# Adding the second set of gathered edge rows in the DMA instead of on GpSimd, in a four-layer graph network

### What is the reference?

```python
m = concatenate([x[src], x[dst], edge_attr], axis=1) @ W1 + b1   # W1: (2*512+64) x 512
m = mish(m) @ W2 + b2
m = mish(m)
agg = segment_sum(m, dst, 10000)
```

### What does the change do?

There is one set of gather tiles, `part`. The rows of `from_src` are gathered into it as before. Two tiles later than that gather, in the same step in which the index of tile t is staged and the source rows of tile t-1 are gathered, GpSimd issues the gather of `from_dst` for tile t-3 with `compute_op=ALU.add`, so that the DMA adds the rows onto those in SBUF. The addition on GpSimd is gone, and `first_z` waits for the second gather's landing.

```diff
-        part = [st.slots(st.sb, f"part{n}_", 4, [P, D]) for n in range(2)]
+        part = st.slots(st.sb, "part", 4, [P, D])
...
                 def gather(t, s):
-                    for n, table in enumerate((from_src, from_dst)):
-                        nc.gpsimd.indirect_dma_start(out=part[n][s][:, :], in_=table[:, :], out_offset=None,
-                                                     in_offset=bass.IndirectOffsetOnAxis(ap=idx[n][s][:, 0:1], axis=0))\
-                            .then_inc(gathered[n][s], 16)
+                    nc.gpsimd.indirect_dma_start(out=part[s][:, :], in_=from_src[:, :], out_offset=None,
+                                                 in_offset=bass.IndirectOffsetOnAxis(ap=idx[0][s][:, 0:1], axis=0))\
+                        .then_inc(gathered[0][s], 16)
+
+                def gather_onto(t, s):
+                    nc.gpsimd.indirect_dma_start(out=part[s][:, :], in_=from_dst[:, :], out_offset=None,
+                                                 in_offset=bass.IndirectOffsetOnAxis(ap=idx[1][s][:, 0:1], axis=0),
+                                                 compute_op=ALU.add).then_inc(gathered[1][s], 16)
 
                 def stage_and_gather(t, s):
                     wait(pool, staged, 2 * t)
                     wait(pool, first.z_made, t - 4)
+                    if not isinstance(t, int) or t > 2:
+                        wait(pool, gathered[0][(s - 3) % 4], landed(t - 3, (s - 3) % 4, 4))
                     for n, lst in enumerate(("src_list", "dst_list")):
                         wait(pool, gathered[n][s], landed(t, s, 4) - 16)
                         nc.gpsimd.tensor_copy(idx[n][s][:, :], c[lst][:, bass.ds(t, 1)]).then_inc(staged, 1)
                     if not isinstance(t, int) or t > 0:
                         gather(t - 1, (s - 1) % 4)
-
-                def last_gather():
-                    pool.wait_ge(staged, 2 * NET)
-                    pool.wait_ge(first.z_made, NET - 4)
-                    gather(NET - 1, (NET - 1) % 4)
-
-                def add_parts(t, s):
-                    if isinstance(t, int) and t == NET - 3:
-                        last_gather()
-                    for n in range(2):
-                        wait(pool, gathered[n][s], landed(t, s, 4))
-                    nc.gpsimd.tensor_tensor(part[0][s][:, :], part[0][s][:, :], part[1][s][:, :], ALU.add)\
-                        .then_inc(parts_added, 1)
-
-                over_tiles(pool, NET, 4, (0, stage_and_gather), (3, add_parts))
+                    if not isinstance(t, int) or t > 2:
+                        gather_onto(t - 3, (s - 3) % 4)
+
+                over_tiles(pool, NET, 4, (0, stage_and_gather))
+                pool.wait_ge(staged, 2 * NET)
+                pool.wait_ge(first.z_made, NET - 4)
+                gather(NET - 1, (NET - 1) % 4)
+                for t in range(NET - 3, NET):
+                    pool.wait_ge(gathered[0][t % 4], landed(t, t % 4, 4))
+                    gather_onto(t, t % 4)
...
                 def first_z(t, s):
                     wait(dve, z_product, t + 1)
-                    wait(dve, parts_added, t + 1)
+                    wait(dve, gathered[1][s], landed(t, s, 4))
                     wait(dve, first.made, t - 3)
-                    nc.vector.tensor_tensor(first.z[s][:, :], p_z[s % 2][:, :], part[0][s][:, :], ALU.add)\
+                    nc.vector.tensor_tensor(first.z[s][:, :], p_z[s % 2][:, :], part[s][:, :], ALU.add)\
                         .then_inc(first.z_made, 1)
```

More of the change, by code:

```diff
@@ L681, in edge_messages @@
         weights, zeroed, zero_row = st.sem("weights"), st.sem("zeroed"), st.sem("zero_row")
-        staged, at_made, z_product, parts_added = (st.sem(n) for n in
-                                                   ("staged", "at_made", "z_product", "parts_added"))
+        staged, at_made, z_product = (st.sem(n) for n in ("staged", "at_made", "z_product"))
         gathered = [st.slots(st.dma_sem, f"gathered{n}_", 4) for n in range(2)]
```

### Where does the old version spend its time?

One profiled execution on the slowest core, in us unless ns is written; L12 is line 12 of the kernel. 1 busy time (PEld: TensorE's weight loads), 2 busy tenths in 40 slices (PEclk: granted clock), 3 DMA queues, 4 the chain that ended last, 5 costly groups with the idle time before them and its releaser, 6 DMA issues. The chain is left out here.

```text
span 4221.7 us, 64469 instructions
## 1 busy us (share of the span) xinstructions
PE 3334.5 (79%) x15056; PEld 2424.8 (57%) x15056; DVE 2765.1 (65%) x6040; ACT 1222.3 (29%) x2877; POOL 2206.5 (52%) x2770
## 2 busy tenths in 40 slices
PE   6999999599995988888563998799401649975799
PEld 4888888455553767776211787688300127741577
DVE  5333333389994899999332898888313648843699
ACT  0111111068884555555110111222100112211222
POOL 1111111476662788887253676566584657755332
PEclk9999999789997999999587999899755879998899
DMA  3333333444442444343275576688301869978698
GB/s 114 118 115 116 118 115 116 143 135 141 142 142 88 130 130 129 129 129 103 72 245 184 167 217 185 205 258 258 94 6 23 264 196 302 308 239 249 226 294 268
DMA packets 384132, 698.27 MB, mean 165 GB/s; under 512 B 93570, under 2 KB 96177, under 8 KB 383922
## 3 DMA queue, kind: packets, MB, share of 16 engines
q1 hardware_dynamic: 313026, 505.52, 36.5%
q0 software_dynamic: 71024, 191.80, 16.2%
HBM read 403.29 MB, written 293.71 MB: 165 GB/s over the span
## 5 line engine op out<-in xcount | busy, mean ns | idle before, releaser
L929 PE MATMUL sums_p_sum<-sums_msg,sums_same 128*128 128x512 f32 x474 | 308.2, 752 | 180.9 <-DMA sums_msg<-x,sums_idx 77.5
L235 PE MATMUL sort_p_out<-sort_w_lo,sort_xT_hi 128*128 128x512 f32 x948 | 370.7, 391 | 0.0
L235 PE MATMUL sort_p_out<-sort_w_hi,sort_xT_hi 128*128 128x512 f32 x948 | 370.5, 391 | 0.0
L429 DVE TENSOR_TENSOR sort_res<-sort_p_out,sort_bias 128x512 f32<-128x512 f32 x158 | 109.3, 692 | 389.9 <-PE sort_p_out L235 389.9
L929 PEld LDWEIGHTS sums_p_sum<-sums_msg,sums_same 128*128 128x128 f32 x474 | 82.8, 215 | 405.5 <-issue 238.3
L532 POOL CAST sort_pos_i<-sort_rank 125x1 int32 (+1 forms) x80 | 17.0, 213 | 570.2 <-DVE sort_rank L418 513.4
L904 DVE COPY sums_res<-sums_p_sum 128x512 f32<-128x512 f32 x237 | 163.3, 689 | 226.6 <-PE sums_p_sum L929 226.3
L235 PE MATMUL sort_p_out<-sort_w_hi,sort_xT_lo 128*128 128x512 f32 x948 | 271.4, 408 | 0.0
L235 PEld LDWEIGHTS sort_p_out<-sort_w_lo,sort_xT_hi 128*128 128x128 f32 x948 | 178.0, 188 | 40.4
L235 PEld LDWEIGHTS sort_p_out<-sort_w_hi,sort_xT_hi 128*128 128x128 f32 x948 | 177.9, 188 | 39.7
L894 ACT CAST sums_same<-all_same 128x128 f32 (+1 forms) x237 | 69.7, 297 | 429.2 <-PE sums_p_sum L929 390.3
(11 more groups left out here) (438 smaller groups left out, 10532.9 us busy)
## 6 DMA issues: line engine op xcount, KB each, us to landing
sums<-sums_res SPq DMA_DIRECT2D x237, 256.0 KB, 4.2
from_src<-sort_res SPq DMA_DIRECT2D x79, 256.0 KB, 2.0
from_dst<-sort_res SPq DMA_DIRECT2D x79, 256.0 KB, 2.6
from_x<-sort_res SPq DMA_DIRECT2D x79, 256.0 KB, 2.0
sums<-messages_res SPq DMA_DIRECT2D x79, 256.0 KB, 2.0
update_fx<-from_x SPq DMA_DIRECT2D x79, 256.0 KB, 2.6
x<-update_res SPq DMA_DIRECT2D x79, 256.0 KB, 4.1
conv_xt<-x SPq DMA_DIRECT2D x79, 256.0 KB, 3.1
```

The costliest lines, as they stand in the source:

```text
L235: ins = nc.tensor.matmul(out, x_half[:, i, :], w_half[:, j, :], start=n == 0, stop=n == len(products) - 1)
L429: nc.vector.tensor_tensor(res[n][s % 2][:, :], p_out[n][:, :], bias[n][:, :], ALU.add)\
L929: nc.tensor.matmul(p_sum[s][:, :], same[s][:, :], msg[s][:, :], start=True, stop=True)\
```

### What were the times without the change?

| | |
|---|---|
| median time of three runs | 4226.2 us |
| span of the profiled execution | 4221.7 us |
| first and last `first_z` of the edge stage, start | 850.6 and 1299.7 us, 79 tiles |
| busy in the stretch 1000 to 1100 us: TensorE | 100.00 us, granted clock 1.00 |
| the same: VectorE | 99.17 us |
| the same: ScalarE | 83.24 us |
| the same: GpSimd | 62.82 us |
| the same: DMA share and rate | 0.47, 139 GB/s |
| TensorE takes up the turn of the edge attributes (L814) of two successive tiles | 1001.80 and 1007.62 us |

### What was predicted before the run?

TensorE's 5.82 us tile bounds the kernel before; after the change GpSimd's 6.7 us index-slot loop does, 0.9 us over. Over 75 steps 67 us, with issuing time 72: 4226 + 72 = 4298 us, range 4228 to 4400.

### What happened to the run time?

New time over old: 1.0247, so slower.

The changed kernel takes 4330.73 us (median of 4 runs, 4324.82 to 4332.56), beside 4225.83 us of the kernel before on the same chip (4224.21 to 4227.6): a ratio of 1.0247, 95% interval 1.0232 to 1.0261. It is about 105 us slower.

What follows compares the result with a forecast made beforehand.

Steps and rivals of the forecast that it cites:

- That the removal brings nothing: Edge stage: VectorE's 2.16 us instruction falls to about 0.7 us, off the path; TensorE's 5.82 us tile is not shortened.
- The loop over the index slot: GpSimd, edge stage: each step awaits the previous step's accumulating gather; loop about 5.7 us with a plain landing, 6.7 us accumulating.
- The size of the accumulating gather: Second gather, edge stage: reading the destination adds an estimated 1.0 us, a landing of 4.6 us.
- The prediction's rival: Second gather: addition nearly free for the DMA, landing 3.7 us or less, loop under 5.82 us, 4226 us; within 0.2%: 0.16.
- The slower way out: GpSimd's loop, edge stage: landing or issue doubles, 2 to 3 us a tile, slower than forecast; no chance of its own.

### Why was the prediction right, and where it fell short?

**The main cause.** The changed kernel is 105 us slower because GpSimd waits, in 75 of its 79 steps, for the landing (the end of the transfer) of the accumulating gather that it issued as the last thing of the step before. It is about to write an index slot, and this gather still holds that slot: with four slots, tile t uses the one of tile t-4. The loop (index copy, 1.98 us to the issue, some 5.15 us to the landing, next index copy) took 7.13 us in a turn in the middle of the stage and 7.19 us on average of 74 turns. The tile of TensorE, which set the pace until then, takes 5.82 us. With eight index slots instead of four, which cuts the loop and leaves the accumulating gathers as they are, the kernel took 4229.15 us beside 4229.26 us of the kernel before (ratio 0.9994, 0.9985 to 1.0004): all of the loss is gone, although the gather took 5.5 us to land there. With four slots and the accumulating gather issued one step earlier it took 4229.49 us.

**That the removal brings nothing: right.** The prediction said that TensorE sets 5.82 us a tile with or without the addition on GpSimd, and that the 2.16 us instruction of VectorE would fall to about 0.7 us off the path. It fell to 0.69 us. With the addition cut to one column of 512, which leaves the destination part out of the sum in the others, and nothing else changed, the time was 4228.09 us (ratio 1.0002, 0.9992 to 1.0012) while VectorE's busy time fell from 99.17 to 75.51 of 100 us. A VectorE at 99% had looked like a bound; it was one of its instructions, made longer by another engine, that filled its tile. That TensorE has no idle time in the same stretch, and keeps its tile of 5.82 us where GpSimd adds nothing, shows that TensorE was the bound. The Trainium skill, page "SBUF — State Buffer", section "Who interferes with whom", says that a VectorE instruction with two SBUF inputs contends with a GpSimd instruction that reads SBUF. The trace agrees: of VectorE's instructions the one that ran beside GpSimd's addition of 1.29 us took a median 2160 ns, and 683 ns once the addition was gone. The two in the kernel before:

```profile
1002.60 2.16 DVE L657 SCALAR_TENSOR_TENSOR messages_msg<-messages_second_w,messages_second_z 128x512 f32<-128x512 f32 x1
1002.92 1.29 POOL L739 TENSOR_TENSOR messages_part<-messages_part 128x512 f32<-128x512 f32 x1
```

**The loop over the index slot: right.** The prediction said that each step would wait for the accumulating gather issued in the step before, since both need one index slot. It took 1.96 us from copy to issue and 0.1 us for the semaphore; measured were 1.98 and 0.05 us. It also said that with a plain gather's landing the loop would be as long as TensorE's tile, with nothing to spare. With the second gather made plain (it overwrites the source rows, so that the sum leaves them out) and the order of work kept, a turn lasted 5.81 us and the kernel took 4233.32 us (ratio 1.0005, 0.9996 to 1.0015): so near that it can't be said which of the two held the other in that turn.

**The size of the accumulating gather: too small.** The term mis-sized is the extra time that an accumulating gather needs to land. The prediction put 1.0 us on the plain 3.6 us, from the spread of the landings alone; measured were 5.1 - 3.6 = 1.5 us, and 5.1 against 3.7 us beside the kernel with the same order of work and a plain second gather. A tile in the middle of the stage thus grew by 1.40 us and not by 0.9, and the forecast of 4298 us was 33 us short of 4330.73. 75 waiting steps at 7.19 - 5.82 = 1.37 us are 103 us; with the 2.2 us by which the first `first_z` starts later that is the 105. That it comes out so exactly is in part chance, as the kernel before takes its first four tiles in 4.3 to 4.9 us each and not in 5.82. Part of the extra time is the issue itself, with which the landing time begins: GpSimd is at it for 1.87 us instead of 1.10 (1.29 in the same order of work with a plain gather).

**The two other ways out.** The prediction's rival was that the addition costs the DMA nearly nothing, so that the gather lands in 3.7 us or less and the time stays at 4226 us. The gather lands in 5.1 us, so it did not happen; what the time would have been, the kernel with the plain second gather shows: 4233.32 beside 4229.26 us. The slower way out, 2 to 3 us a tile if landing or issue doubled, did not happen either: the landing grew by 1.5 us and the issue from 1.10 to 1.87 us.

### What carries over to other kernels?

Before moving work from an engine to the DMA, look for what waits on that DMA's landing and count the steps between issue and wait: small helper tiles such as an index list have slots too, and here they were held until the landing. The same transfer cost nothing measurable when it was issued two steps ahead of the wait on its slot, and 1.4 us a tile when it was issued in the step before. And an engine that is busy for 99% need not be the bound, as one of its instructions may be made longer by another engine: look at whether a third engine has no idle time, or at a stretch where the thing that stretches is absent.

### What did the runs show of the hardware?

An accumulating gather uses the DMA engines about twice as long as a plain one for the same 256 KB. In the kernel before the software queue had 31.1% of 16 engines from 900 to 1280 us with two plain gathers in 5.82 us: 1.81 us a tile, 0.905 us a gather. With eight slots, one plain and one accumulating gather had 47.8% of nearly the same tile: 2.78 us, so 2.78 - 0.905 = 1.87 us for the accumulating one. The queue's bytes are listed as the same (191.80 MB in all), its packets rose from 71024 to 76080, 64 for each of 79 gathers. The Trainium skill, page "DMA: Bandwidth & Descriptors", section "Rules for kernel authors", says that an accumulating DMA reads its destination and writes it later. Twice the engine time agrees with that; the rows show no separate read.

GpSimd takes longer to issue it: a median 1557 ns with eight slots, against 950 ns of a plain gather in the kernel with the addition cut to one column (1097 ns in the kernel before). In both kernels in which each step waited for a landing the issue took longer still: 1867 ns accumulating, 1290 ns plain. What prolongs it there was not isolated.

VectorE's instruction is held up for as long as GpSimd adds. In the kernel before, near the end of the stage, two additions followed each other, and the instruction beside them took 3.40 us:

```profile
1281.64 3.40 DVE L657 SCALAR_TENSOR_TENSOR messages_msg<-messages_second_w,messages_second_z 128x512 f32<-128x512 f32 x1
...
1281.95 2.53 POOL L739 TENSOR_TENSOR messages_part<-messages_part 128x512 f32<-128x512 f32 x2
```

It ended 1281.64 + 3.40 - 1281.95 - 2.53 = 0.56 us behind the two additions; beside a single one it ended 1002.60 + 2.16 - 1002.92 - 1.29 = 0.55 us behind it.
